# Log of dt inside the decays, output halves summed in SBUF, and the skip term on VectorE in a state-space mixer kernel

**Profile.** One profiled execution on the slowest core, in us unless ns is written; L12 is line 12 of the kernel. 1 busy time (PEld: TensorE's weight loads), 2 busy tenths in 40 slices (PEclk: granted clock), 3 DMA queues, 4 the chain that ended last, 5 costly groups with the idle time before them and its releaser, 6 DMA issues.

```text
span 2161.9 us, 33838 instructions
## 1 busy us (share of the span) xinstructions
PE 2000.6 (93%) x11288; PEld 1537.9 (71%) x11288; DVE 1615.7 (75%) x2927; ACT 1410.7 (65%) x2692; POOL 1324.2 (61%) x1233
## 2 busy tenths in 40 slices
PE   8899996799999998999899999999999999999868
PEld 4666575677777777777777777777777777777655
DVE  5777574577887787787878877787787778777766
ACT  1566524577767777777777768776766777677621
POOL 4455240367757676767576757765876678667651
PEclk9999997899999999999999999999999999999879
DMA  4000010333223323232332222323322323222201
GB/s 166 2 0 0 1 55 20 92 97 110 77 72 104 111 66 99 72 116 74 93 103 84 83 88 94 102 65 96 98 88 79 93 88 102 66 93 83 90 14 40
DMA packets 125707, 166.05 MB, mean 77 GB/s; under 512 B 37777, under 2 KB 88977, under 8 KB 121330
## 3 DMA queue, kind: packets, MB, share of 16 engines
q1 hardware_dynamic: 125554, 164.11, 23.6%
HBM read 159.88 MB, written 4.20 MB: 76 GB/s over the span
## 4 chain that ended last, share of the span: by engine, by line
PE 33%; DVE 23%; POOL 15%; issue 10%; ACT 6%; SPq 0%; DMA 0%; DVEq 0%; POOLq 0%; ACTq 0%
PE p_out L102 10%; DVE conv L806 9%; PE p_gate_intra L102 7%; PE p_mix L102 6%; POOL x_dt L2126 3%; DVE w_out L1880 3%; POOL x_to_state L2121 3%; POOL x_skip L2099 3%; DVE state L2007 3%; PE p_gate_intra L1686 3%; POOL w_gate L2080 2%; PE pM L102 2%; ACT wq_t L1763 1%; DVE x_skip L2005 1%; POOL w_x L825 1%
## 5 line engine op out<-in xcount | busy, mean ns | idle before, releaser
L102 PE MATMUL p_out<-w_out,yT 128*128 128x512 f32 x1536 | 395.2, 407 | 40.6 <-DVE acc L1934 40.5
L102 PEld LDWEIGHTS p_out<-w_out,yT 128*128 128x128 f32 x1536 | 293.7, 193 | 122.6 <-issue 51.6
L2135 POOL TENSOR_TENSOR wq_t<-wq_t,cb 128x1024 f32<-128x1024 f32 x128 | 313.4, 2448 | 98.5 <-ACT wq_t L1763 98.3
L806 DVE SCALAR_TENSOR_TENSOR conv<-p_mix,unit_small,conv 128x511 f32<-128x511 f32 (+2 forms) x384 | 286.4, 746 | 109.7 <-ACT conv L784 100.5
L102 PE MATMUL p_gate_intra<-x_high,w_gate 128*128 128x512 f32 x1024 | 353.9, 407 | 5.8 <-ACT x_and_gate L1772 4.6
L102 PE MATMUL p_mix<-x_high,w_x 128*128 128x512 f32 x1024 | 353.4, 406 | 1.4 <-DVE x_low L1147 1.4
L1763 ACT ACTIVATE wq_t<-wq_t,minus_cum 128x128 f32<-128x128 f32 x1024 | 324.9, 391 | 3.6 <-DVE wq_t L1898 2.2
L794 ACT ACTIVATE x_and_gate<-conv 128x512 f32<-128x512 f32 x128 | 80.8, 631 | 272.4 <-DVE conv L806 272.2
L102 PEld LDWEIGHTS p_gate_intra<-x_high,w_gate 128*128 128x128 f32 x1024 | 194.2, 190 | 46.2 <-issue 5.8
L102 PEld LDWEIGHTS p_mix<-x_high,w_x 128*128 128x128 f32 x1024 | 193.5, 189 | 42.3 <-DVE x_low L1147 1.8
L2121 POOL TENSOR_TENSOR x_to_state<-x_tokens,group_dt_end 128x512 f32<-128x512 f32 x96 | 115.9, 1207 | 171.8 <-ACT x_tokens L1731 171.8
(11 more groups left out here) (244 smaller groups left out, 4309.0 us busy)
## 6 DMA issues: line engine op xcount, KB each, us to landing
cum_all<-cum_rows SPq DMA_DIRECT2D x128, 512.0 KB, 3.7
exp_cum<-exp_rows SPq DMA_DIRECT2D x192, 128.0 KB, 3.3
w_staged<-in_w_gate SPq DMA_DIRECT2D x16, 1024.0 KB, 5.4
w_raw_tiles<-in_w_x SPq DMA_DIRECT2D x64, 256.0 KB, 3.0
w_staged<-in_w_out SPq DMA_DIRECT2D x16, 1024.0 KB, 4.9
w_raw_tiles<-in_w_bc SPq DMA_DIRECT2D x16, 256.0 KB, 5.4
x<-in_x SPq DMA_DIRECT2D x1, 2048.0 KB, 18.6
out<-x_and_gate SPq DMA_DIRECT2D x8, 256.0 KB, 2.0
```

What stands on the lines that cost most here:

```text
L102: last = pe.matmul(dst, left[a](k), right[b](k), start=k == 0 and n_ == 0, stop=stop and k == tiles - 1 and n_ == 2)
L806: m = dve.scalar_tensor_tensor(self.conv[:, par, back:], self.p_mix[:, bank, 0:SEQ - back], w[:, TAPS - 1 - back:TAPS - back], self.conv[: ...
L2135: pool.tensor_tensor(decay[:, k % 2], decay[:, k % 2], cb[:, c].unsqueeze(1).to_broadcast([P, UNIT_HEADS, P]), ALU.mult).then_inc(decay_do ...
```

**Timings so far.**

| | before |
|---|---|
| median time of 3 runs | 2162.05 us |
| the profiled execution's own time | 2163.59 us |
| its span in the trace | 2161.9 us |
| TensorE busy, whole span | 2000.6 us (93%) |
| VectorE / ScalarE / GpSimd busy, whole span | 1615.7 / 1410.7 / 1324.2 us |
| from 990 to 1210 us: TensorE / VectorE / ScalarE / GpSimd busy | 211.05 / 175.05 / 162.06 / 156.27 us of 220 |
| granted clock from 990 to 1210 us | 1.00 |
| L2005 VectorE, carried term plus skip term, 128x512 | 95 of 691 ns (330 to 2080 us) |
| L2099 GpSimd, skip term; L2126 GpSimd, tokens times dt | 128 of 1201 ns; 128 of 1398 ns |

**Computes.**

```python
dt = softplus(dt + dt_bias); dA = dt * A
cum = cumsum(dA, within a chunk)
Ldec = where(i >= j, exp(cum_i - cum_j), 0)
scores = (C_i . B_j) * Ldec * dt_j
y_intra = scores @ x
states = sum_j dt_j * exp(cum_last - cum_j) * B_j x_j
y_inter = (C * exp(cum)) @ carried_state
y = y_intra + y_inter + D * x
g = y * silu(gate)
g = g * rsqrt(mean(g*g over a group) + eps) * norm_w
out = g @ out_w.T
```

**Change tried.** The table of dt holds log(dt) instead, made once ahead of the mixer, and it is the bias of the decays' exponentials; the exponent is made per head by VectorE as min(cum_i, cum_j) - cum_j, in eight instructions for one. The tokens are no longer multiplied by dt for the inner products, and the scale of the tokens for the state is exp(cum_last - cum + log dt) from ScalarE. The tables have two buffers and are no longer copied. The tokens `xtok` have two buffers.

The sum of the two output halves goes to SBUF, which frees `p_out`; ScalarE scales it and GpSimd adds it to `acc`, up to three steps later. In the last group VectorE does both at once, as before.

GpSimd no longer makes the skip term: VectorE makes it, in four instructions of 128 columns, together with the sum with the carried term, or alone where a sequence begins.

At unit changes the high part of y comes amid ScalarE's exponentials of the step before, and its low part is VectorE's first work of the step. The squares of y come ahead of the gate's silu. Three channel tiles of B and C come one step earlier.

```diff
-            extra = {(0, 0): ("bc", 1, 1), (1, 4): ("bc", 0, 0), (1, 5): ("bc", 0, 1), (1, 6): ("bc", 1, 0)}
+            extra = {(0, 0): ("bc", 1, 1), (1, 3): ("bc", 0, 0), (1, 4): ("bc", 0, 1), (1, 5): ("bc", 1, 0)}
...
+                act.activation(log_dt[:], dt[:], ACT.Ln, bias=head_small[:, 3:4]).then_inc(soft, 1)
...
                         pe.wait_ge(decay_done, s + 1)
-                        pe.wait_ge(xdt_done, s + 1)
+                        pe.wait_ge(flip_out, s + 1)
                         wait(pe, sq_done, s)
                         for h in range(UNIT_HEADS):
                             j, a = divmod(h, 2)
-                            m = pe.matmul(p_intra[a * HEAD_P:(a + 1) * HEAD_P, j * P:(j + 1) * P], xdt[:, h],
+                            m = pe.matmul(p_intra[a * HEAD_P:(a + 1) * HEAD_P, j * P:(j + 1) * P], xtok[:, k % 2, h],
                                           decay[:, k % 2, h], start=True, stop=True)
...
                         if before:
-                            wait(pe, skip_sum, n_carries(g, k + 1))
+                            wait(pe, xskip_done, s + 1)
                             square_sums(*before, p_inter)
...
+                def scale_out(g, c):
+
+                    act.wait_ge(out_free, step(g, CHUNKS + c) + 1)
+                    act.wait_ge(rms_done, g * CHUNKS + c + 1)
+                    act.activation(half_out[:, c], half_out[:, c], ACT.Copy, scale=rms[:, c:c + 1]).then_inc(out_scaled, 1)
...
-                        m = act.activation(decay[:, k % 2, h], decay[:, k % 2, h], ACT.Exp, bias=neg[:, c, head:head + 1])
+                        m = act.activation(decay[:, k % 2, h], decay[:, k % 2, h], ACT.Exp, 
+                                           bias=tab[:, s // STEPS % 2, 1, c, head:head + 1])
...
                         if c == 0:
                             if before:
-                                high_y(*before)
...
+                                square_y(*before)
                                 silu_gate(s)
-                                square_y(*before)
...
                             if not (last and half):
-                                decay_exps(s + 1, (k + 1) % STEPS)
+                                decay_exps(s + 1, (k + 1) % STEPS, 0, UNIT_HEADS // 2)
+                                high_y(g, k)
+                                decay_exps(s + 1, (k + 1) % STEPS, UNIT_HEADS // 2)
...
-                    mine = slice(half * UNIT_HEADS, (half + 1) * UNIT_HEADS)
-                    dve.tensor_tensor(decay[:, k % 2], cumB[:], over(logs[:, 0, c, mine], P), ALU.min).then_inc(arg_done, 1)
+                    for h in range(UNIT_HEADS):
+                        head = half * UNIT_HEADS + h
+                        own = tab[:, s // STEPS % 2, 0, c, head:head + 1]
+                        m = dve.tensor_scalar(decay[:, k % 2, h], cumB[:, h], own, own, ALU.min, ALU.subtract)
+                    m.then_inc(arg_done, 1)
...
                     dve.wait_ge(out_done, step(g, k) + 1)
-                    dve.tensor_tensor(p_out[:], p_out[:], half_out[:, c], ALU.add).then_inc(halves_done, 1)
+                    dve.tensor_tensor(half_out[:, c], p_out[:], half_out[:, c], ALU.add).then_inc(out_free, 1)
...
-                    dve.wait_ge(rms_done, at_ + 1)
-                    dve.scalar_tensor_tensor(acc[:, c], p_out[:], rms[:, c:c + 1], acc[:, c],
-                                             ALU.mult, ALU.add).then_inc(out_free, 1)
...
+                def skip_part(g, k):
+
+                    half, c = divmod(k, CHUNKS)
+                    src = chunk_of(X, c // CPS, c % CPS)
+                    for j in range(UT):
+                        gain = skip[:, g % 2, half, j:j + 1]
+                        if carries(c):
+                            m = dve.scalar_tensor_tensor(xskip[:, j], src[:, j], gain, p_inter[:, j * P:(j + 1) * P],
+                                                         ALU.mult, ALU.add)
+                        else:
+                            m = dve.tensor_scalar(xskip[:, j], src[:, j], gain, None, ALU.mult)
+                    m.then_inc(xskip_done, 1)
...
                     for k in range(STEPS):
...
+                        if c == 0 and before:
+                            y_low_part(*before)
                         if older:
                             mean_square(*older)
                         if older and older[1] >= CHUNKS:
                             out_halves(*older)
-                        if c > 1 and k + 1 < STEPS:
-                            arguments(s + 1, k + 1)
+                        if c > 1 and not (last and k == STEPS - 1):
+                            arguments(s + 1, (k + 1) % STEPS)
...
-                        if older and older[1] >= CHUNKS:
-                            out_sum(*older)
...
-                            skipped = xskip[:].rearrange("p j t -> p (j t)")
-                            dve.tensor_tensor(skipped, p_inter[:], skipped, ALU.add).then_inc(skip_sum, 1)
+                            skip_part(g, k)
...
-                    pool.tensor_tensor(xskip[:], chunk_of(X, c // CPS, c % CPS), over(dg[:, half], P),
-                                       ALU.mult).then_inc(xskip_done, 1)
+                def add_out(g, c):
+
+                    at_ = g * CHUNKS + c
+                    pool.wait_ge(out_scaled, at_ + 1)
+                    pool.tensor_tensor(acc[:, c], acc[:, c], half_out[:, c], ALU.add).then_inc(acc_done, 1)
...
-                            pool.tensor_tensor(xdt[:], xtok[:], over(dtg[:, c, mine], HEAD_P),
-                                               ALU.mult).then_inc(xdt_done, 1)
```

More of the change, by code:

```diff
@@ L645, in events @@
         for e in self.steps[k]:
-            if not (last and k >= CHUNKS + CPS):
+            if not (last and (k >= CHUNKS + CPS or (k >= CHUNKS and e[0] == "bc"))):
                 out.append((e, fill, conv))
@@ L709, in __init__ @@
         self.cumB = n.sb("cum_all", [P, UNIT_HEADS, P])
-        self.tab = n.sb("tables_in", [P, 3, CHUNKS, 2 * UNIT_HEADS])
-        self.skip = n.sb("skip_in", [P, 2, UT])
+        self.tab = n.sb("tables_in", [P, 2, 3, CHUNKS, 2 * UNIT_HEADS])
+        self.skip = n.sb("skip_in", [P, 2, 2, UT])
         self.x_high = n.sb("x_high", [P, KT, SEQS * SEQ], F32R)
@@ L742, in group_tables @@
         heads = slice(first, first + 2 * UNIT_HEADS) if isinstance(first, int) else bass.ds(first, 2 * UNIT_HEADS)
+        par = (g + ahead) % 2
         for i in range(2):
-            sp.dma_start(self.tab[:, i], tables[:, i, :, heads]).then_inc(self.in_tables, 16)
-        sp.dma_start(self.tab[:, 2], last[:, :, heads].to_broadcast([P, CHUNKS, 2 * UNIT_HEADS])).then_inc(self.in_tables, 16)
+            sp.dma_start(self.tab[:, par, i], tables[:, i, :, heads]).then_inc(self.in_tables, 16)
+        sp.dma_start(self.tab[:, par, 2], last[:, :, heads].to_broadcast([P, CHUNKS, 2 * UNIT_HEADS])).then_inc(self.in_tables, 16)
         for a in range(2):
-            sp.dma_start(self.skip[a * HEAD_P:(a + 1) * HEAD_P].rearrange("p h j -> p (h j)"),
+            sp.dma_start(self.skip[a * HEAD_P:(a + 1) * HEAD_P, par].rearrange("p h j -> p (h j)"),
                          skips[g + ahead, a:a + 1].to_broadcast([HEAD_P, UNIT_HEADS])).then_inc(self.in_tables, 16)
@@ L984, in _ @@
                                  ).then_inc(to_dram, 16)
-                for i in (1, 0):
-                    sp.wait_ge(th_out, CHUNKS if i else 2 * CHUNKS)
+                for i in (0, 1):
+                    sp.wait_ge(th_out, (i + 1) * CHUNKS)
                     sp.dma_start(keep["table_dram"][:, i], tables[:, i]).then_inc(to_dram, 16)
@@ L1489, in n_feeds, with n_decays @@
             return g * (2 * PER_HALF) + sum(feeds(i % CHUNKS) for i in range(k))
+        def n_decays(g, k):
+            return g * (2 * SEQS * (CPS - 2)) + sum(feeds(i % CHUNKS) and carries(i % CHUNKS) for i in range(k))
         def step(g, k):
@@ L1528, in group @@
                         if k == 2 and not last:
-                            sp.wait_ge(group_done, g * 3 + 2)
+                            sp.wait_ge(exp_done, step(g, 0) + 1)
+                            wait(sp, xskip_done, step(g, 0))
                             front.group_tables(sp, keep["table_dram"], keep["last_dram"], d["skip"], g, 1)
@@ L1856, in group @@
                             keep_half(*before)
+                        if half and c > 1 and not last:
+                            scale_out(g, c - 2)
+                        if k in (1, 2) and not first:
+                            scale_out(g - 1, CHUNKS - 3 + k)
                         if (k + 1) % CPS:
@@ L1954, in ahead_norm @@
                     for i in ahead.NORMED[k]:
-                        dve.wait_ge(out_free, step(GROUPS - 1, CHUNKS + i) + 1)
+                        dve.wait_ge(acc_done, (GROUPS - 1) * CHUNKS + i + 1)
                         ahead.moments(dve, i, acc[:, i])
@@ L1970, in group @@
```

(57 more changed lines are left out.)

114 lines of the change are left out of this document (57 added, 57 removed).

**Effect.** The edit saved 1.7% of the run time.

The changed kernel took 2127.29 us (median of 4, 2117.76 to 2127.82) against 2160.99 us before: a ratio of 0.9828, 95% interval 0.98 to 0.9857, so 33.7 us (1.7%) faster. Its profiled execution is the fastest of the four and took 2117.76 us (span 2115.8 us). Of the 46.1 us between the two spans, some 7 lie ahead of the mixer, in code that is alike in both kernels (the first gate product begins at 396.1 us before and 389.0 after): from 160 to 330 us the granted clock was 0.95 in the trace before and 0.99 in the one after.

A forecast was written before the change was run, and what follows sets the result against it. The prediction took TensorE to bound the mixer, busy about 211 of every 220 us, so only its idle time could be won: 32 + 12 + 5 - 2 = 47 us, giving 2115 us, range 2083 to 2147.

The forecast's parts named there:

- The waits behind the sum into `acc`: TensorE's 24 waits at unit changes, 38.8 us from 330 to 2080 us; about 32 us were forecast to go.
- holds TensorE up little: GpSimd in the mixer: it loses two operations a step, but was said to delay TensorE little; no sum given.
- The squares' readings: TensorE's waits for two readings of the squares, 19.2 and 13.3 us; some 12 us forecast won, VectorE reaching the squares earlier.
- The output product running long: After the longest waits, 4.51 us against 3.02; about 1.5 us at each of eight group changes, 5 of 12 us counted.
- Log dt ahead of the mixer: Making the log of dt before the mixer was forecast to cost 1 to 2 us.
- nearly even: VectorE's step: exponents up to 1.6 us against 1.68, skip 0.8 against 0.69, while the last sum, 0.75 us, leaves second-half steps.
- The way to the other side: VectorE's short instructions not overlapping: 1.0 us a step more, 64 us against 47, ending near 2180 us; slower had chance 0.09.

**Why the forecast came out right, and what in it was wrong.**

The forecast was 2115 us, 47 us faster, from 2083 to 2147; measured were 2127.3 us, 33.7 us faster. The direction and the range held. Several steps did not, and that the range held is in part luck: the largest wait counted on went to zero as forecast, but much of its time came back in other waits, and more time than counted was won in TensorE's own work.

**The main cause.** Two parts of the change are each needed for the gain: the output part (the halves summed in SBUF, so that the output product's bank is free at once, with ScalarE's scale and GpSimd's addition), and the skip term's move from GpSimd to VectorE. Beside 2161 to 2164 us of the kernel before, the change took 2127.3 us. With only its sum of the halves put back in PSUM it took 2164.2, with only its skip term put back on GpSimd 2161.5, and the kernel before with the whole output part added and nothing else took 2152.0. That these two parts are enough together is not shown: no run leaves out log dt, with its relief of GpSimd, alone.

Traces of five group periods show where the time went. In the whole change the 21.8 us of waits for the sum into `acc` are gone and 11.8 more stand behind the decays (19.0 us against 7.2); TensorE's idle time fell from 45.7 to 33.7 us, and its busy time for the same products by 10.8 us, the cause of which is open for the most part. With the output part alone the 21.8 us were gone too, but the idle time fell only to 43.5: TensorE stood longer for the decays (16.1 us), for the tokens that go into the state (7.0 against 1.7), for the squares (16.4 against 14.1) and for y's low part (3.1). With the skip term back on GpSimd in the changed kernel the idle time is 45.7 again, and the products run 8.1 us longer. Beside the whole change the waits for the tokens are then 8.1 us against 3.1, for y's low part 5.6 against 1.2, and for the decays 21.7 against 19.0. So the skip term's move did not take away the wait for the decays; it shortened the others. For the tokens the order of GpSimd's work shows how: a skip multiplication of 1.04 us no longer stands ahead of them.

**The waits behind the sum into `acc`: 32 of 38.8 us counted as won.** The row went to zero as forecast, and the time did not follow. This is the step that failed: it took the end of one wait for the end of TensorE's idling. In the last group 10.3 us of it became 9.5 us of waiting for y's low part, and within the groups the decays took over. The forecast added that GpSimd "holds TensorE up little", read from the waits of the kernel before. The longest wait behind GpSimd was 0.8 us there, 2.5 with the output part alone and 2.3 in the whole change. In the latter two GpSimd had itself been idle for 1.1 and 3.1 us, waiting for ScalarE's exponentials, ahead of which ScalarE now also scales an output half in 0.71 us; so what came to light at this wait is ScalarE's lateness, by way of GpSimd. How much of it that scale makes, and how much the end of the wait for `acc`, was not tested.

**The squares' readings: 12 of 32.5 us.** They fell to 26.8 us, so 5.7. Of the 32.5, 13.1 us stood in the last group, and there 12.6 are left.

**The output product running long: 5 us.** This was about right, though not at each group change. In the trace before, four of the seven waits of 2.9 to 3.3 us ahead of the last group were followed by a product of 4.3 to 5.5 us, together 6.8 us more than at 3.02 each; the granted clock was 0.83 in the ten microseconds around one of them, where the product took 4.51 us. The other three, of 2.93 to 2.95 us, were followed by products of 3.02 to 3.04. In the changed kernel one such product is left, 4.62 us behind a wait of 2.31 for the decays, with a granted clock of 0.83 from 1420 to 1430 us; behind a wait of 2.28 that ends at 1216.8 us the clock was 1.00 from 1217 to 1222 us. So some 5 us came back here, and the length of the wait alone does not tell where. The output product's busy time over the mixer fell by more, 11.1 us; the rest is open.

**Log dt ahead of the mixer: 1 to 2 us.** From the first transposition of the mixer's input to the first gate product it took 65.4 us before and 65.8 after, so about 0.3 us.

**VectorE "nearly even".** This failed too. The eight exponents take 2.13 us where GpSimd rests, 0.27 us each and not the 0.20 of the two neighbouring instructions read for it, and 4.32 us in a step where GpSimd multiplies beside them; over the kernel 359 us against 202 for the single instruction. The skip term took 108 us with the carried term and 65 alone, against 66 for the old addition. VectorE's busy time rose by 182 us.

**The way to the other side (some 1.0 us more of VectorE in each step, 64 us in all).** Its premise came true, and more, its consequence did not: with the exponents back in one instruction VectorE had 142 us less to do, and the kernel took 2116.5 us, 6.5 to 10.8 us less than with eight, the larger part of it won in the last group. Within the groups VectorE took most of the extra work in time in which it had waited before: over five group periods its waits fell from 198 us before to 67 in the changed kernel.

**The order of y's parts at unit changes**, to which the forecast gave no sum of its own, is worth nothing that shows: with it put back the change took 2123.0 us, at the same ratio of 0.9828.

**Why VectorE and GpSimd hold each other up.** In these traces VectorE and GpSimd take turns where VectorE reads only SBUF: a 128x512 sum of two tensors in SBUF took 0.75 us when it began first and 2.81 us when it began 0.13 us behind a 2.39 us multiplication. With one operand in PSUM, four instructions of 0.28 us ran at full pace within such a multiplication. The Trainium skill, "SBUF — State Buffer", section "Who interferes with whom", has it that a VectorE instruction with two SBUF inputs contends with a GpSimd instruction that reads SBUF, over a port pair that is an exclusive lock, and that one with at most one SBUF input outside the two-port modes does not. On the sum and on the skip term these traces agree. So the output half moved to SBUF needed another engine for its last sum: with the halves summed in SBUF and VectorE still doing the last sum, its mean rose from 0.75 to 2.04 us and the kernel took 2186.9 us, 1.1% more than before. And the skip term fused with the carried term in PSUM is a read that GpSimd doesn't hold up.

**What to carry to other kernels.**

When an engine with an in-order queue waits behind one late result, the other results that are nearly as late don't show in its waits; before counting that wait as won, look for what is next, and for which engine is late behind it: the one that a wait names can itself have been waiting. Before a tensor moves from PSUM to SBUF, see which engines then work on it at the same time: a VectorE sum of 0.75 us became one of 2.04 us on average. A part that is worth little alone can still be needed: undo parts one at a time from the changed kernel, and also add them one at a time to the old one.

**What the runs showed of the hardware that was not expected.**

- A VectorE scalar-tensor-tensor of 128x512 with both tensors in SBUF took 0.75 us or 2.81 us, by whether GpSimd's multiplication began after it or before it; from PSUM it kept to 747 ns on average.
- Eight VectorE instructions of 128 columns with two scalars by pointer took 2.13 us, 0.27 us each, where two neighbouring instructions of 128 columns from PSUM began 0.20 us apart; beside a 2.42 us GpSimd multiplication the eight took 4.32 us.
- A wait of 2.94 us of TensorE was followed by a granted clock of 0.83 over 10 us and a product of 4.51 us for 3.02. In the same trace a wait of 2.95 us was followed by a product of 3.04 us at a granted clock of 1.00.
